# The order of SyncE's three jobs in one iteration of a gated delta-rule recurrence

### What does this kernel compute?

```python
def step(state, inp):
    q_t, k_t, v_t, a_t, b_t = inp
    pred = jnp.einsum('bhde,bhd->bhe', state, k_t)
    error = v_t - pred
    update = jnp.einsum('bhe,bhd->bhde', b_t[..., None] * error, k_t)
    state = a_t[..., None, None] * state + update
    out = jnp.einsum('bhde,bhd->bhe', state, q_t)
    return (state, out)
_, ys = lax.scan(step, state0, (qt, kt, vt, at, bt))
```

### What does the change do?

SyncE's iteration issues `spread_y` of tile t+2 first, then the load of tile t+5 (and `load_end` where a group begins), then the store of tile t-1. The gates in front of each job stay the same.

```diff
             def iteration(t):
+                sk.do(spread_y, t.plus(2))
                 sk.do(load, t.plus(LEAD))
                 if t.j + LEAD < TILES and (t.j + LEAD) % GROUP == 0:
                     load_end((t.j + LEAD) // GROUP)
                 sk.do(store, t.plus(-1))
-                sk.do(spread_y, t.plus(2))
                 g, part = (t.j + LEAD) // GROUP + 2, (t.j + LEAD) % GROUP
                 if g < GROUPS and 6 <= part < 6 + C // 2:
                     load_rows(g, part - 6)
```

### Where does the old version spend its time?

The page is one execution under the profiler, slowest core; times in us unless marked ns, Lnnn a source line. Parts: engine busy times, 40 slices in busy tenths (PEclk is TensorE's granted clock), DMA queues, the critical chain, the costliest instruction groups (busy, mean ns, idle before and its releaser), DMA issues. The chain is left out here.

```text
span 1814.8 us, 59693 instructions
## 1 busy us (share of the span) xinstructions
PE 1224.2 (67%) x20196; PEld 1017.0 (56%) x20197; DVE 1226.3 (68%) x2971; ACT 1004.4 (55%) x2484; POOL 576.5 (32%) x728
## 2 busy tenths in 40 slices
PE   0058888048888888600789888889987970688870
PEld 0047777037777777500566666667766860577760
DVE  1646666349999999748977987984433646466653
ACT  0347776036666666400667677777864534567750
POOL 0622221603333333430434234353311217222226
PEclk9999999569999999855799999999997985799995
DMA  7821111624444444326588698777757979111116
GB/s 261 278 67 52 49 49 47 182 81 166 162 158 158 160 165 158 138 104 225 162 265 256 194 296 244 226 221 208 200 143 222 318 244 285 45 52 52 49 49 178
DMA packets 214674, 298.03 MB, mean 164 GB/s; under 512 B 39858, under 2 KB 158258, under 8 KB 213810
## 3 DMA queue, kind: packets, MB, share of 16 engines
q1 hardware_dynamic: 184946, 256.54, 45.7%
q10 hardware_dynamic: 23488, 23.63, 4.0%
q0 software_dynamic: 6144, 16.79, 3.1%
HBM read 147.40 MB, written 122.19 MB: 149 GB/s over the span
## 5 line engine op out<-in xcount | busy, mean ns | idle before, releaser
L1040 POOL TENSOR_TENSOR a_kbd<-a_kqt,const_mask_sb 128x1024 f32<-128x1024 f32 x64 | 125.7, 1964 | 285.0 <-ACT a_kqt L944 285.0
L1542 POOL TENSOR_TENSOR c_kv<-c_qkv_in,c_rec_in 128x256 f32<-128x256 f32 x128 | 96.1, 771 | 359.1 <-DMA c_rec_in<-records 349.6
L1250 PE MATMUL c_ps_s<-c_ybd,c_state 128*16 128x128 f32 x4096 | 137.9, 288 | 33.3 <-issue 20.1
L1017 DVE TENSOR_TENSOR a_kbd<-a_kqt,const_mask_sb 128x1024 f32<-128x1024 f32 x64 | 147.4, 2304 | 9.8 <-ACT a_kqt L944 9.8
L1250 PEld LDWEIGHTS c_ps_s<-c_ybd,c_state 128*16 128x16 f32 x4096 | 116.8, 101 | 51.1 <-issue 45.8
L1212 PE MATMUL c_ps_wwt<-c_tbd,c_kv 64*32 64x64 f32 x4096 | 57.1, 229 | 114.5 <-DVE c_tbd L1390 98.9
L650 DVE TENSOR_TENSOR fe_h_hl<-fe_psh,fe_h_hl 128x512 fp32r<-128x512 f32 x160 | 110.3, 692 | 31.4 <-ACT fe_h_hl L592 28.0
L1413 DVE TENSOR_TENSOR c_state<-c_ps_st,c_tmp 128x256 f32<-128x256 f32 x128 | 51.8, 421 | 110.2 <-PE c_ps_st L1257 107.3
L493 PE MATMUL fe_psx<-const_ident_sb,fe_xs 128*128 128x128 f32 x160 | 32.4, 286 | 135.2 <-DMA fe_xs<-slot_rows 135.2
L450 POOL CAST fe_cur1a<-fe_w1a 128x256 fp32r x80 | 32.0, 400 | 282.7 <-PE fe_psa L506 269.5
L889 PE MATMUL a_ps_g<-a_kbd,a_kqt 128*32 128x128 f32 x2048 | 74.1, 283 | 70.0 <-issue 29.0
(11 more groups left out here) (175 smaller groups left out, 3804.4 us busy)
## 6 DMA issues: line engine op xcount, KB each, us to landing
c_ybd<-c_y_sb SPq DMA_DIRECT2D x256, 128.0 KB
c_qkv_in<-projections SPq DMA_DIRECT2D x64, 384.0 KB, 3.4
c_rec_in<-records SPq DMA_DIRECT2D x64, 296.0 KB, 3.9
projections<-a_proj SPq DMA_DIRECT2D x64, 256.0 KB, 2.7
projections<-a_tok SPq DMA_DIRECT2D x64, 256.0 KB, 2.1
chunk_products<-a_gram SPq DMA_DIRECT2D x64, 256.0 KB, 2.3
records<-c_record ACTq DMA_DIRECT2D x16, 672.0 KB
fe_xs<-slot_rows SPq DMA_DIRECT2D x80, 128.0 KB, 2.0
```

The costliest lines, as they stand in the source:

```text
L1017: dve.tensor_tensor(kbd[:, t.p, 0].rearrange("p h (b t) -> p h b t", b=B), kqt[:, t.p, 0:B, 0].unsqueeze(1).broadcast_to([P, HALF, B, C]), ...
L1040: pool.tensor_tensor(kbd[:, t.p, 1].rearrange("p h (b t) -> p h b t", b=B), kqt[:, t.p, B:2 * B, 0].unsqueeze(1).broadcast_to([P, HALF, B, ...
L1250: last = pe.matmul(ps_s[m * QUAD:m * QUAD + HD, b], state[:, t.p, b, m], ybd[:, t.p, :, m, b], start=True, stop=True)
```

### How fast was the old version?

| what | value |
|---|---|
| time, median of 3 runs | 1806.07 us (1802.4 to 1808.93) |
| profiled execution, own time | 1816.49 us |
| profiled execution, span | 1814.8 us |
| mean granted TensorE clock | 0.897 |
| TensorE busy | 1224.2 us (67%) |
| VectorE busy | 1226.3 us (68%) |
| ScalarE busy | 1004.4 us (55%) |
| GpSimd busy | 576.5 us (32%) |

### Did it help?

The edit cost 4.0% of the run time.

| | before | changed |
|---|---|---|
| time, median | 1806.22 us (1802.4 to 1808.93, 4 runs) | 1877.3 us (1872.8 to 1885.42, 4 runs) |
| ratio, 95% interval | | 1.040 (1.0354 to 1.0447) |
| profiled execution, own time | 1816.49 us | 1885.42 us |
| profiled execution, span | 1814.8 us | 1883.7 us |

What follows compares the result with a forecast made beforehand. The prediction gave SyncE slack and took the later load to delay TensorE's solve: 4 us in the last group, 2 for the store, 4 for earlier groups and row loads, less 1, sum +9 us; 1815 us, between 1804 and 1830.

Steps and rivals of the forecast that it cites:

- SyncE has slack, so the spread's place gains little: SyncE's queue: 62 waits, 162.8 us together, are for ScalarE's copy of y, so moving the spread first brings little.
- The move rotates the loop, and loads lose one iteration of lead: SyncE's loop: behind the spread of t+2 comes the load of t+5, was t+6; stores come one iteration later.
- The solve starts about 0.5 us late: Last group: kv ready 7.8 us after the spread's start, solve about 0.5 us late; 4 us over 15 iterations.
- From that solve to the spread are 6.07 us: Last group: 7.8 + 6.07 makes two iterations take 13.9 us where they take 13.4, about 0.25 us each.
- Earlier groups run slower and have more slack: Groups before the last: their late loads, together with row loads just ahead of a spread, were put at 4 us.
- A late store and row loads ahead of a spread cost a little: Late store may hold ScalarE's copy, about 2 us; row loads with earlier groups' late loads, 4 us.
- The waits for records at group starts give 1 us back: SyncE at three group starts: waits of 5.1 us no longer stand ahead of a spread, 1 us back.

### Why the forecast had the right cause and an eighth of the loss

**The main cause.** The change turns the loop so that behind the spread of tile t+2 there comes the load of tile t+5, where it was that of t+6. The load loses an iteration of lead, and in about every second iteration TensorE's solve has to wait for what is made from it. With only the load late and the store put back ahead of the spread the kernel took 1876.91 us, ratio 1.034 (1.0299 to 1.038); with the rest of the change kept and the load moved back to the tile six ahead, the ratio was 1.004 (1.002 to 1.0059) and 1.0023 (1.0005 to 1.0042) in two measurements. The change as a whole is at 1.040 (1.0354 to 1.0447), 71 us.

**"SyncE has slack, so the spread's place gains little": held.** Before, 62 of SyncE's waits (162.8 us) were for ScalarE's copy of y. After the change they are 61 of 239.4 us, for 64 spreads. With the spread first and the lead given back the kernel was no faster than before (1.004 and 1.0023).

**"The move rotates the loop, and loads lose one iteration of lead": held**, by the measurements of the main cause.

**"The solve starts about 0.5 us late": this step failed.** The forecast followed the load through GpSimd's `kv` only, ready 7.8 us from the spread's start. The solve also needs VectorE's `tbd`, and that was the later one. A late load makes `tbd` and `kv` start at the same moment, and VectorE's four operations then take 2.69 us, not the 1.14 us they took when GpSimd was idle; the median operation went from 349 to 706 ns. The solve of the cycle that starts with the spread at 1317.33 began at 1327.15, 9.8 us later, where a solve before the change began 7.3 us after the spread (1294.51 to 1301.85). So it is 2.5 us late, not 0.5. With one wait added that keeps GpSimd's `kd` and `gq` behind `tbd`, `tbd` took 1.97 us and the kernel 1854.77 us, ratio 1.0254 (1.0212 to 1.0297): 22 us of the loss by the medians, 26 by the ratios, hang on GpSimd's work beside VectorE's and on what follows from it. The Trainium skill, page "SBUF — State Buffer", section "SBUF: two separate sides", describes a port pair that VectorE's two-port operations and GpSimd share under an exclusive lock for a whole instruction. The trace agrees with operations that alternate so, and doesn't show the lock itself: a 0.34 us `tbd` operation takes 0.70 us while GpSimd runs operations of 0.62 to 0.66 us, and the pair of `kv` operations is hardly longer (1.25 us against 1.20).

**"From that solve to the spread are 6.07 us": this failed too.** The forecast carried over a stretch measured at full clock. In the changed kernel it is 7.50 us (1327.15 to 1334.65): TensorE had idled 2.32 us for `tbd`, the granted clock in the next 3 us is 0.56, and eight transposes take 1.97 us instead of 1.09. Where the gap was 1.72 us (with `kd` and `gq` held back) the clock stayed at 1.00 and the stretch took 6.1 us. The length of the gap alone doesn't decide: in the changed kernel the clock also stayed at 1.00 over the 3 us from the solves at 1311.31 and 1362.05, behind gaps of 2.77 and 2.56 us, and with the store put back it was 0.63 behind one of 1.98 us (solve at 1391.94). What else decides is open. The Trainium skill, page "TensorE: Matmul & The Clock Gate", section "HAM oscillation — how this bites in real kernels", tells of waits for data in a loop that throttle TensorE again and again. The trace agrees in part, as the dip comes back (0.56 over 1327 to 1330 us, 0.62 over 1344 to 1348.5), but behind four of the last group's seven waits only. Together, 2.5 us and 1.4 us are the 3.9 us by which two iterations grew, from 13.4 to 17.3. The changed kernel's own cycles without a dip bear the split out: from the solves at 1311.31 and 1362.05 to the next that waited are 15.9 and 16.0 us, and from those with a dip 17.3 to 18.3 us.

**"Earlier groups run slower and have more slack": wrong.** The first three groups lost 25.0, 11.8 and 9.7 us, two thirds of the 70.8. The rows that the forecast rested on came from the last group alone. An iteration made long by a slow engine isn't slack for a load that is released late. In the first group a load took longer as well: from the issue of its second part to the start of `tbd` 4.7 us, against 3.7 us in the cycle of the last group above. The changed kernel's timeline has there

```profile
906.65 2.69 DVE L1390 TENSOR_SCALAR c_tbd<-c_rec_in,const_mask_b_sb 128x256 f32<-128x256 f32 x4 [2.01 <-DMA c_rec_in<-records]
...
909.45 0.85 PE L1212 MATMUL c_ps_wwt<-c_tbd,c_kv 64*32 64x64 f32 x64 [3.36 <-DVE c_tbd L1390]
```

for a load whose second part was issued at 901.95: VectorE stands 2.0 us, and TensorE 3.4. The clock had a part too: the first group's mean fell from 0.94 to 0.86, but the third's did not (0.99 and 1.00), and it lost 9.7 us all the same. `tbd` also stands in VectorE's program order ahead of the gate inversion, which so waits with it; how much of the early groups' loss comes that way was not separated by a run.

**"A late store and row loads ahead of a spread cost a little": about right.** The store was put at 2 us and the rows, with the early groups' late loads, at 4. Everything of the change but the late load measures 0.2 to 0.4% (4 to 7 us): with the spread first, the store late and the load's lead given back. Putting the row loads back gave 1.0019 (1.0003 to 1.0034) against 1.0023 (1.0005 to 1.0042), so that the split is open.

**"The waits for records at group starts give 1 us back"**: they are gone (5.1 us in three waits before), but nothing in the times can be put down to it.

### What carries over to other kernels?

Moving one job in an in-order queue's loop changes what every other job in it is ordered behind; write down, for each, which tile now follows which wait, and follow a late load through every engine that reads it to the last one ready, not the first. When a load's lead is used up its consumers all start at once, so price them as they run side by side, not as they ran one after another, and price what follows a new gap on TensorE at the clock that it leaves behind. Check the slack in every phase of the loop. Giving the lead back took no further buffer here, since the fourth was there already.

### What did the runs show of the hardware that was not expected?

- VectorE's fp32 multiply by a per-partition scalar, 128x256, took 349 ns in the median with GpSimd mostly idle and 706 ns beside GpSimd's two-input operations. GpSimd's own hardly grew: `kv` from 623 to 665 ns, `kd` and `gq` from 662 and 663 to 664.
- A wait added to GpSimd, which keeps `kd` and `gq` behind `tbd`, made the changed kernel faster, 1854.77 us against 1877.3, and brought the last group's mean granted clock from 0.93 to 0.99.
- In the last group TensorE's granted clock fell to 0.56 over the 3 us behind a gap of 2.32 us, and stayed at 1.00 behind one of 1.72 us in the kernel with the added wait. But it also stayed at 1.00 behind one of 2.77 us, and was 0.63 behind one of 1.98 us with the store put back, so that the gap's length alone doesn't set it.
- With 680 KB of loads issued just ahead of it, a spread of 512 KB was waited for until 3.7 us after its last issue (at most 2.8 us before), and the kernel took 1905.59 us though the late tile arrived sooner.
